# A quarter of the first weights taken straight from f32, and the latents' reciprocal moved to ScalarE, in an attention and expert kernel

## The chip, the cores and the metric

One Trainium2 chip, 8 cores: core c works on half c % 2 of sequence c // 2 (2048 tokens of 1024). No data passes between cores. The metric is the time of one execution on the device in microseconds, that of the slowest core.

## What is computed

The reference, cut to what matters:

```python
Q, K, V = x @ wq, x @ wk, x @ wv                      # 16 heads of 64
local = softmax(Q K^T / 8 over a window of 256) V
GQ = x @ wgq                                          # 8 latent heads of 64
GK, GV = pool64(x @ wgk), pool64(x @ wgv)             # 64 latents
rem = softmax(GQ GK^T / 8, causal by chunk) GV @ r_out_w
out = sigmoid(Q . gl) * local + sigmoid(Q . gr) * rem
x = layernorm(x + out @ w_out)
# 8 experts, top 2 of softmax(router + 0.1 * language weights)
h = gelu(x @ w1[e] + b1[e]); y = h @ w2[e] + b2[e]    # 1024 -> 4096 -> 1024
x = layernorm(x + sum of top_p * y)
```

## The kernel before

Every engine has a program of its own (`tensor_program` and so on), and the order on each is written out by hand with semaphores. Work has two parts.

**Attention.** The 2048 tokens are done in two halves of 1024. For each half: transposes, keys, queries and values; then `latent(b)` with two stretches of 512 tokens (m = 2b, 2b + 1), then `local(b)`, 16 heads for each of 8 tiles of 128 tokens, into which the output projection, layer norm and router of earlier tiles are woven. In a latent stretch there are four pieces p of 128 latent columns (two heads each). For a piece TensorE does `lat_queries` (L451, into bank p), ScalarE copies them (`lat_query_copy`, L1513), TensorE does `lat_scores` (L457, bank 4 or 5), ScalarE the Exp (`lat_exp`, L1520), VectorE the mask (`lat_mask`, L863), TensorE `lat_values` (L465): the sums of the exponentials, by a matmul with a block of ones, into bank 6 and the values into bank 7. VectorE takes the reciprocal of the sums and multiplies (`lat_norm`, L869) into `latT`. The next piece's `lat_values` waits for that product (`v_lat`), since there is one pair of banks. After piece 3, `lat_out` (L474) multiplies `latT` with `r_out_w` in banks 0 to 3.

**Expert layers.** Tokens are put into blocks of 128 by expert. Experts are ranked by their number of blocks; group g of 8 belongs to the expert of rank g and has 5 slots of one block. An expert with over 5 blocks puts the others into free slots of later groups; such a slot is `foreign` and must have its expert's weights loaded again. Slots 3 and 4 of group 1 and slots 1 to 4 of groups 2 to 7 may be foreign; whether one is, only the data say, so the DMA is always issued, with row numbers out of bounds (it then moves nothing) where the slot isn't. In a group TensorE does the first layer for all 5 slots (L781, weights `w1A`, four quarters c of 2 MB in bf16) and then the second layer for all 5 (L809, weights `w2B`, four quarters).

Weights come as f32 from the host. For `w1`, GpSimd casts all of it during attention: 128 DMAs `cast(i)` (L1669) of 512 KB bf16 from `w1` to the DRAM tensor `w1s`, two in flight at a time. `CA` gives the numbers of casts after which the queue turns to a `scatter(b, i)` (L1704): eight indirect DMAs, one after another, which write token numbers into the lists of experts when `v_vi` says that VectorE has the places; one cast is put behind each. For `w2` no cast is made ahead: `own_second(gr, c, k)` fetches 1 MB pieces straight from f32 into bf16 `w2B`, 16 to a group, and SyncE stores the four quarters of the first `NST` = 6 groups to `w2s` for foreign slots of later groups.

The order on GpSimd's queue in group gr: for slots j = 1 to 4 and quarters c: `first_weights(slot j, c)` (L1778; only if foreign; waits until TensorE is done with the quarter in slot j - 1), then `own_second(gr, j - 1, c)`. Then the token numbers of the next group (`ids`). In the second layer, for j = 0 to 4: `second_bias`; then for c = 0 to 3 `second_weights(slot j + 1, c)` (L1784; waits until TensorE is done with quarter c in slot j), and behind c = 0 of slots j = 0 to 3 `own_first(gr + 1, j)` (L1731), quarter j of the next group's `w1A` from `w1s`. `tokens` follow slot 1, the `first_biases` slot 2. TensorE's first layer waits per quarter on `d_wA[c]` (own weights) and in foreign slots on `d_fA[c]`; the second layer on `d_wB[c]` and `d_fB[c]`.

SyncE's queue in a group: four stores of `w2B` quarters, each when its quarter has landed, and then five stores of results to `ys`.

The rows of `w1s` for the expert of a group are in `wh`, those of foreign slots in `wi`, and those of `w2s` in `w2i`; `whf` has the row numbers of the f32 tensors in 16 pieces.

Of the kernel before, what the change touches and what calls it, by code (L numbers as in the profile page):

```python
# [10 lines left out]
BF16 = mybir.dt.bfloat16  # L11
# [27 lines left out]

NP0 = 60  # L40
NP1 = 108

CA = (46, 103, 120)
# [31 lines left out]
def build_program():  # L75
# [36 lines left out]
    w1s = nc.dram_tensor("w1s", [NE * 4 * 128, 8192], BF16).ap()  # L112
    w2s = nc.dram_tensor("w2s", [NE * 4 * 128, 8192], BF16).ap()
# [6 lines left out]
    with es:  # L120
# [123 lines left out]
        w2i = sbf("w2i", [128, 4 * NSLOT], I32)  # L244
# [52 lines left out]
        d_ws = sem("d_ws")  # L297
        d_fA = [sem(f"d_fA{i}") for i in range(4)]
# [35 lines left out]
        s_le = sem("s_le")  # L334
        s_ex = sem("s_ex")
# [49 lines left out]


# [3 lines left out]
        def tensor_program(t):  # L390
# [428 lines left out]
        def vector_program(v):  # L819
# [49 lines left out]
            def lat_norm(own, m, p):  # L869
                z = 4 * m + p  # L870
                v.wait_ge(t_ll, z + 1)
                v.reciprocal(rc[:, :], PB[6][:, :]).then_inc(v_own, 1)  # L872
                own += 1
                v.wait_ge(v_own, own)
                if p == 0 and m >= 1:
                    v.wait_ge(t_rem, 4 * m)
                v.tensor_tensor(latT[:, p * 512:(p + 1) * 512], PB[7][:, :], rc[:, :],
                                ALU.mult).then_inc(v_lat, 1)
                return own
# [342 lines left out]
            v.tensor_scalar(whb[:, 0:8], perm[:, :], 512.0, cst[:, C_P:C_P + 1], ALU.mult, ALU.add)  # L1222
# [117 lines left out]
            v.tensor_scalar(t40[:, :], exf[:, :], 512.0, -FAR, ALU.mult, ALU.add)  # L1340
            v.tensor_scalar(hom[:, :], ess[:, :], 512.0, -FAR, ALU.mult, ALU.add).then_inc(v_own, 1)
# [12 lines left out]
            for c in range(4):  # L1354
# [149 lines left out]
        def scalar_program(s):  # L1504
# [552 lines left out]
```

## Time and profile before

| | us |
|---|---|
| timed runs, median of 3 (lowest, highest) | 2409.91 (2409.35, 2429.34) |
| profiled execution, its own time | 2426.51 |
| span of its slowest core, 7 | 2425.0 |
| spans of cores 0 to 3 | 2374.2, 2396.4, 2371.8, 2400.3 |
| spans of cores 4 to 6 | 2396.5, 2412.2, 2402.9 |
| attention, up to the last scatter's first DMA, core 7 | 0 to 914 |
| expert layers, core 7 | 958 to 2337 |
| gathers, last layer norm and output, core 7 | 2337 to 2425 |

The profile is of one execution; each core has its own span and its own granted TensorE clock. PE is TensorE's matmuls, DVE is VectorE, ACT is ScalarE, POOL is GpSimd, SP is SyncE. A DMA's time to landing is from its issue to its last semaphore update. "DMA share" is the mean busy share of the core's 16 DMA engines in a stretch.

### The profile page before, as it was taken

To read this page: it belongs to the slowest core of one execution; us is meant where nothing else is said; L and a number is where in the kernel's file an instruction comes from. 1 tells how busy PE (TensorE), PEld (TensorE's weight loads), DVE (VectorE), ACT (ScalarE), POOL (GpSimd) and SP (SyncE) were. 2 spreads that over 40 slices of the span, in tenths; PEclk is the share of its full clock that TensorE was granted. 3 is DMA by queue.
4 is the path that set the end of the run, shared out by engine and by line. 5 is a ranking of instruction groups with operands and counts; after the bars stand their busy time and mean duration, and the time that the engine had idled before them with its cause. 6 is when DMAs were issued, how large, how long until landed. Compare 5 with 4: busy or idle time off the path is not lost.

```text
span 2425.0 us, 43069 instructions; the slowest of 8 cores (2371.8 to 2425.0 us)
## 1 busy us (share of the span) xinstructions
PE 1968.3 (81%) x16985; PEld 1293.3 (53%) x16985; DVE 779.9 (32%) x1603; ACT 449.1 (19%) x813; POOL 684.8 (28%) x780
## 2 busy tenths in 40 slices
PE   2796687798478761999989899899999999999950
PEld 1342254453145441957838549549649659559420
DVE  3235544443653433334203113103113113113125
ACT  0001244400034330201202102102102102002016
POOL 2110000200001115221344344244344344344242
PEclk9897666699666665999999988788788788788865
DMA  9989999999999963997957759658759657457448
GB/s 189 175 169 152 130 139 140 141 147 131 113 120 138 140 119 122 227 268 168 231 197 154 217 159 186 176 168 178 207 158 179 192 167 126 124 158 120 174 128 332
DMA packets 105203, 403.60 MB, mean 166 GB/s; under 512 B 42096, under 2 KB 44464, under 8 KB 93616
## 3 DMA queue, kind: packets, MB, share of 16 engines
q0 software_dynamic: 81584, 274.59, 64.3%
q1 hardware_dynamic: 23424, 126.25, 14.9%
q8 instruction: 141, 2.31, 0.4%
q14 instruction: 54, 0.44, 0.1%
HBM read 893.87 MB, written 168.03 MB: 438 GB/s over the span
## 4 chain that ended last, share of the span: by engine, by line
PE 66%; DMA 16%; DVE 7%; issue 6%; ACT 3%; POOL 2%; DVEq 0%; SPq 0%; ACTq 0%; POOLq 0%
PE ps L809 24%; PE ps L781 22%; DMA w1A<-w1s,wi 5%; PE ps L568 3%; PE ps L437 3%; DMA xb<-x_comb 3%; DVE rc L872 2%; PE ps L596 2%; PE ps L516 2%; DMA w2B<-ys,yi 2%; DMA w2B<-w2s,w2i 2%; PE ps L480 1%; PE ps L423 1%; DMA W<-wv_s 1%; DMA idtab<-KT 1%
## 5 line engine op out<-in xcount | busy, mean ns | idle before, releaser
L781 PE MATMUL ps<-xTs,w1A 128*128 128x128 bf16 x10240 | 653.9, 233 | 41.3 <-DMA w1A<-w1s,wi 22.9
L781 PEld LDWEIGHTS ps<-xTs,w1A 128*128 128x128 bf16 x10240 | 645.9, 105 | 47.6 <-issue 46.6
L809 PE MATMUL ps<-w2B,hT 128*128 128x512 bf16 x2560 | 650.5, 424 | 22.1 <-DVE yst L1474 13.2
L809 PEld LDWEIGHTS ps<-w2B,hT 128*128 128x128 bf16 x2560 | 270.3, 106 | 394.8 <-issue 316.4
L1624 ACT ACTIVATE hT<-ps 128x512 bf16<-128x512 f32 x320 | 191.0, 597 | 1096.2 <-DVE ps L1458 1095.0
L1458 DVE TENSOR_TENSOR ps<-ps,b1s 128x512 f32<-128x512 f32 x320 | 223.8, 700 | 457.1 <-PE ps L781 452.5
L1474 DVE TENSOR_TENSOR yst<-ps,b2s 128x512 f32<-128x512 f32 x80 | 51.5, 686 | 539.8 <-PE ps L809 539.8
L1674 POOL DMA_DIRECT2D w1s<-w x128 | 63.5, 496 | 542.9 <-DMA w1s<-w 535.1
L1787 POOL DMA_INDIRECT w2B<-w2s,w2i x104 | 102.9, 989 | 293.1 <-PE ps L809 280.9
L1579 ACT ACTIVATE Pt<-ps 128x384 bf16<-128x384 f32 x256 | 122.8, 488 | 256.7 <-PE ps L516 256.6
L1780 POOL DMA_INDIRECT w1A<-w1s,wi x104 | 102.7, 988 | 236.4 <-PE ps L781 224.3
L1738 POOL DMA_INDIRECT w2B<-w,whf x128 | 126.6, 989 | 35.8 <-issue 35.8
L532 PE MATMUL ps<-V,Pt 128*128 128x65 bf16 x768 | 80.5, 224 | 47.5 <-DVE Pt L913 40.4
L913 DVE TENSOR_TENSOR Pt<-Pt,maskT_s 128x256 bf16<-128x256 bf16 x224 | 64.4, 291 | 163.7 <-ACT Pt L1579 162.4
L516 PE MATMUL ps<-QT,KT 64*128 64x128 bf16 x768 | 110.5, 269 | 3.1 <-DVE comb L887 3.1
L532 PEld LDWEIGHTS ps<-V,Pt 128*128 128x128 bf16 x768 | 61.3, 121 | 91.9 <-issue 80.0
L1772 POOL DMA_INDIRECT b2s<-b,b2i x40 | 39.6, 991 | 211.0 <-DVE yst L1474 199.5
L568 PE MATMUL ps<-wo_t,combT 128*128 128x512 bf16 x256 | 90.2, 494 | 7.1 <-DVE lg L964 7.1
L423 PE MATMUL ps<-xT,W 128*128 128x512 bf16 (+1 forms) x320 | 68.9, 371 | 1.3 <-DVE xT L835 1.2
L437 PE MATMUL ps<-W,xT 128*128 128x512 bf16 x288 | 66.0, 391 | 4.8 <-DMA W<-wv_s 4.8
L1709 POOL DMA_INDIRECT idtab<-tokid_s,vi x32 | 33.4, 1044 | 126.6 <-DMA idtab<-tokid_s,vi 99.0
L516 PEld LDWEIGHTS ps<-QT,KT 64*128 64x128 bf16 x768 | 52.9, 110 | 23.6 <-issue 4.1
(233 smaller groups left out, 1434.2 us busy)
## 6 DMA issues: line engine op xcount, KB each, us to landing
w1s<-w POOLq DMA_DIRECT2D x128, 512.0 KB, 9.7
w2s<-w2B SPq DMA_DIRECT2D x24, 2048.0 KB, 12.6
ys<-yst SPq DMA_DIRECT2D x40, 512.0 KB, 2.7
xb<-x_comb POOLq DMA_DIRECT2D x42, 256.0 KB, 27.6
x_t<-x_comb SPq DMA_DIRECT2D x16, 512.0 KB, 11.3
x1s<-x_t SPq DMA_DIRECT2D x16, 512.0 KB, 10.1
w1A<-x1s SPq DMA_DIRECT2D x4, 2048.0 KB, 18.0
out<-w1A SPq DMA_DIRECT2D x16, 512.0 KB, 7.3
```

What stands on the lines that cost most here:

```text
L437: ins = t.matmul(bank[:, :], xT[:, kc * 1280 + pos * 128:kc * 1280 + pos * 128 + 128], W0[:, kc * 1024 + nh * 512:kc * 1024 + nh * 512 + 512],
L516: ins = t.matmul(PB[u % 3][:, c * 128:(c + 1) * 128], KT[po:po + 64, (h // 2) * 1280 + pos * 128:(h // 2) * 1280 + pos * 128 + 128], QT[po ...
L532: ins = t.matmul(PB[3 + gp % 2][:, (h - first) * 65:(h - first) * 65 + 65], Pt[u % 4][:, c * 128:(c + 1) * 128], V[:, pos * 1040 + h * 65: ...
L568: ins = t.matmul(PB[6 + nh][:, :], combT[:, kc * 128:(kc + 1) * 128], wo_t[:, kc * 1024 + nh * 512:kc * 1024 + nh * 512 + 512], start=(kc ...
L781: ins = t.matmul(PB[q % 4][:, fq * 128:(fq + 1) * 128], w1A[:, c * 8192 + (f8 * 8 + kc) * 128: c * 8192 + (f8 * 8 + kc) * 128 + 128], xTs[ ...
L809: ins = t.matmul(PB[bank + nh][:, :], hT[j][:, f * BT + u * 128: f * BT + u * 128 + 128], w2B[:, c * 8192 + f8 * 1024 + nh * 512: c * 8192 ...
L1458: v.tensor_tensor(PB[q % 4][:, :].rearrange("p (f c) -> p f c", c=BT), PB[q % 4][:, :].rearrange("p (f c) -> p f c", c=BT), b1s[j][:, 4 * ...
L1579: s.activation(Pt[u % 4][:, :], PB[u % 3][:, 0:384], AF.Exp, scale=0.125).then_inc(s_ex, 1)
L1624: s.activation(hT[j][:, q * 4 * BT:(q + 1) * 4 * BT], PB[q % 4][:, :], AF.Gelu).then_inc(s_gelu, 1)
L1738: g.indirect_dma_start(w2B[:, c * 8192 + k * 2048:c * 8192 + (k + 1) * 2048], None, w2_rows, bass.IndirectOffsetOnAxis(ap=whf[:, n:n + 1], ...
L1780: g.indirect_dma_start(w1A[:, c * 8192:(c + 1) * 8192], None, w1s, bass.IndirectOffsetOnAxis(ap=wi[:, c * NSLOT + sl:c * NSLOT + sl + 1], ...
L1787: g.indirect_dma_start(w2B[:, c * 8192:(c + 1) * 8192], None, w2s[0:gr * 512, :], bass.IndirectOffsetOnAxis(ap=w2i[:, c * NSLOT + sl:c * N ...
```

## The change

Two parts. In the latent stretches, ScalarE computes the reciprocal as Exp(-Ln(sum)) (`lat_over`) into one of two buffers (`rc` and half of `x1Tf`), VectorE only multiplies, and pieces alternate between the bank pairs 6, 7 and 0, 1. In the expert layers, only three quarters of `w1` are cast ahead (96 casts). Quarter 3 is fetched by `own_first` in four pieces from f32, and SyncE stores it for the first 6 groups as a fifth quarter in `w2s`, ahead of the four of `w2B`. A foreign slot takes quarter 3 from there (`first_weights`, c = 3), after a wait on the new semaphore `d_w1s`; `own_first(gr + 1, 3)` has that wait too, since it overwrites the quarter that is being stored.

```diff
-CA = (46, 103, 120)
+LVB = (6, 0)
+CA = (42, 84, 92)
+NCAST = 96
...
-    w1s = nc.dram_tensor("w1s", [NE * 4 * 128, 8192], BF16).ap()
-    w2s = nc.dram_tensor("w2s", [NE * 4 * 128, 8192], BF16).ap()
+    w1s = nc.dram_tensor("w1s", [NE * 3 * 128, 8192], BF16).ap()
+    w2s = nc.dram_tensor("w2s", [NST * 5 * 128, 8192], BF16).ap()
...
+        rcs = (rc[:, :], x1Tf[:, 0:512])
...
             def lat_values(m, p):
                 z = 4 * m + p
                 t.wait_ge(v_lm, z + 1)
-                if z >= 1:
-                    t.wait_ge(v_lat, z)
-                t.matmul(PB[6][:, :], onesbd[:, :], eP[z % 2][:, :], start=True, stop=True)
-                t.matmul(PB[7][:, :], GVbd[:, p * 128:(p + 1) * 128], eP[z % 2][:, :],
+                if z >= 2:
+                    t.wait_ge(v_lat, z - 1)
+                if p % 2 == 1:
+                    t.wait_ge(s_gq, z - p + 2)
+                t.matmul(PB[LVB[p % 2]][:, :], onesbd[:, :], eP[z % 2][:, :], start=True, stop=True)
+                t.matmul(PB[LVB[p % 2] + 1][:, :], GVbd[:, p * 128:(p + 1) * 128], eP[z % 2][:, :],
                          start=True, stop=True).then_inc(t_ll, 1)
...
-                        t.wait_ge(d_wA[c], 16 * (g + 1))
+                        t.wait_ge(d_wA[c], (16 if c < 3 else 64) * (g + 1))
...
-            def lat_norm(own, m, p):
+            def lat_norm(m, p):
                 z = 4 * m + p
-                v.wait_ge(t_ll, z + 1)
-                v.reciprocal(rc[:, :], PB[6][:, :]).then_inc(v_own, 1)
-                own += 1
-                v.wait_ge(v_own, own)
+                v.wait_ge(s_lrc, z + 1)
                 if p == 0 and m >= 1:
                     v.wait_ge(t_rem, 4 * m)
-                v.tensor_tensor(latT[:, p * 512:(p + 1) * 512], PB[7][:, :], rc[:, :],
+                v.tensor_tensor(latT[:, p * 512:(p + 1) * 512], PB[LVB[p % 2] + 1][:, :], rcs[z % 2],
                                 ALU.mult).then_inc(v_lat, 1)
...
                     lat_mask(m, 0)
                     lat_mask(m, 1)
-                    own = lat_norm(own, m, 0)
                     lat_mask(m, 2)
-                    own = lat_norm(own, m, 1)
+                    lat_norm(m, 0)
                     lat_mask(m, 3)
-                    own = lat_norm(own, m, 2)
-                    own = lat_norm(own, m, 3)
+                    for p in range(1, 4):
+                        lat_norm(m, p)
...
+            def lat_over(m, p):
+                z = 4 * m + p
+                s.wait_ge(t_ll, z + 1)
+                s.activation(rcs[z % 2], PB[LVB[p % 2]][:, :], AF.Ln).then_inc(s_lls, 1)
+                s.wait_ge(s_lls, z + 1)
+                s.activation(rcs[z % 2], rcs[z % 2], AF.Exp, scale=-1.0).then_inc(s_lrc, 1)
...
                     lat_query_copy(m, 3)
+                    lat_over(m, 0)
                     lat_exp(m, 2)
+                    lat_over(m, 1)
                     lat_exp(m, 3)
+                    lat_over(m, 2)
+                    lat_over(m, 3)
...
             def own_first(gr, c):
-                g.indirect_dma_start(w1A[:, c * 8192:(c + 1) * 8192], None, w1s,
+                if c < 3:
+                    g.indirect_dma_start(w1A[:, c * 8192:(c + 1) * 8192], None, w1s,
...
+                for k in range(4):
+                    n = (4 * c + k) * NE + gr
+                    g.indirect_dma_start(w1A[:, c * 8192 + k * 2048:c * 8192 + (k + 1) * 2048], None, w1_rows,
+                                         bass.IndirectOffsetOnAxis(ap=whf[:, n:n + 1], axis=0),
+                                         bounds_check=bc_wf, oob_is_err=False).then_inc(d_wA[c], 16)
...
             def first_weights(sl, c):
                 g.wait_ge(t_h, 8 * (sl - 1) + 2 * (c + 1))
+                if c == 3:
+                    gr = min(sl // SG, NST)
+                    g.wait_ge(d_w1s, 16 * min(sl // SG + 1, NST))
+                    g.indirect_dma_start(w1A[:, c * 8192:(c + 1) * 8192], None, w2s[0:gr * 640, :],
...
-            for c in range(1, 4):
+            for c in range(1, 3):
                 own_first(0, c)
+            g.wait_ge(v_wh, 2)
+            own_first(0, 3)
...
                             g.wait_ge(t_h, 8 * last + 2 * (j + 1))
+                            if j == 3:
+                                g.wait_ge(d_w1s, 16 * min(gr + 1, NST))
                             own_first(gr + 1, j)
...
                 if gr < NST:
+                    y.wait_ge(d_wA[3], 64 * (gr + 1))
+                    y.dma_start(w2s[(5 * gr + 4) * 128:(5 * gr + 4) * 128 + 128, :],
+                                w1A[:, 3 * 8192:4 * 8192]).then_inc(d_w1s, 16)
                     for c in range(4):
                         y.wait_ge(d_wB[c], 64 * (gr + 1))
```

The rest of the diff fits the row numbers and bounds to it: 384 rows of `w1s` and 640 of `w2s` to an expert or group, and a fifth block of 40 in `w2i`.

## Rows read from the trace of the kernel before

**Rows 1.** The page: engines' busy time, and the software DMA queue's packets, MB, share.

```profile
PE 1968.3 (81%) x16985; PEld 1293.3 (53%) x16985; DVE 779.9 (32%) x1603; ACT 449.1 (19%) x813; POOL 684.8 (28%) x780
...
q0 software_dynamic: 81584, 274.59, 64.3%
```

**Rows 2.** The view of the cores: span and mean granted TensorE clock.

```profile
core 5: 2412.2 us, clock 0.813
...
core 7: 2425.0 us, clock 0.799
```

**Rows 3.** Timeline of the first latent stretch (start us, us, ..., idle before and releaser).

```profile
205.95 3.61 PE L453 MATMUL ps<-xT,W 128*128 128x512 bf16 x16 [1.32 <-DVE GVbd L1127]
...
213.98 0.60 ACT L1518 ACTIVATE GQT<-ps 128x512 bf16<-128x512 f32 x1 [1.29 <-PE ps L453]
...
217.55 0.58 PE L470 MATMUL ps<-eP,onesbd_s 128*128 128x512 bf16 x1 [3.45 <-DVE latT L877]
...
218.66 3.36 DVE L872 RECIPROCAL rc<-ps 128x512 f32<-128x512 f32 x1 [0.93 <-PE ps L471]
...
233.80 8.92 PE L480 MATMUL ps<-ro_t,latT 128*128 128x512 bf16 x32 [4.41 <-DVE latT L877]
```

**Rows 4.** GpSimd: the line of the casts, and the timeline at the last scatter.

```profile
L1674 POOL DMA_DIRECT2D w1s<-w x128: 486/486/544, 169.3 to 886.7; - x128
...
913.98 1.05 POOL L1709 DMA_INDIRECT idtab<-tokid_s,vi  x1 [26.71 <-DVE vi L1068]
```

**Rows 5.** Windows of first-layer halves, groups 6, 5, 1, and group 6 of core 5.

```profile
1990.00:2076.00 86.00, 86.00 (x1311) 85.85 (x1309) 30.92 (x46) 23.29 (x39) 37.63 (x38) 0.81 0.67 113
...
1813.00:1902.00 89.00, 87.21 (x1316) 86.35 (x1314) 31.09 (x46) 23.29 (x39) 37.60 (x38) 0.81 0.93 203
...
1116.00:1202.00 86.00, 77.66 (x1311) 76.31 (x1309) 31.00 (x45) 23.18 (x39) 30.68 (x31) 0.96 0.97 202
...
2022.00:2096.00 74.00, 74.00 (x1318) 73.59 (x1316) 30.93 (x45) 23.29 (x39) 37.59 (x38) 1.00 0.76 131
```

The columns are: stretch and its length, busy us (count) of PE, PEld, DVE, ACT and POOL, granted clock, DMA share, GB/s.

**Rows 6.** Groups of ScalarE's instructions, shapes apart (busy us, mean ns, idle before).

```profile
L1540 ACT ACTIVATE combT<-x_t,ln_s 128x1024 bf16<-128x1024 f32 x16 | 18.4, 1148 | 46.0 <-DVE ln_s L951 46.0
...
L1525 ACT ACTIVATE eP<-ps 128x512 bf16<-128x512 f32 x16 | 9.5, 593 | 15.4 <-PE ps L462 15.4
...
L1511 ACT ACT_TABLE_LOAD x1 | 1.3, 1283 | 193.6 <-PE ps L445 193.6
```

**Rows 7.** Fetches: the w2 pieces of group 6, the w1 quarters issued in group 5.

```profile
L1738 POOL DMA_INDIRECT w2B<-w,whf x16: 986/990/990, 1996.0 to 2061.1; - x16
...
DMA to landing us min/median/max: 6.0/6.1/6.6
...
L1732 POOL DMA_INDIRECT w1A<-w1s,wh x4: 990/991/993, 1907.9 to 1966.3; - x4
...
DMA to landing us min/median/max: 9.1/9.8/9.9
```

**Rows 8.** Timeline of group 0: TensorE, and SyncE's four stores of w2B.

```profile
979.96 10.88 PE L781 MATMUL ps<-xTs,w1A 128*128 128x128 bf16 x192 [2.05 <-DMA w1A<-w1s,wh]
...
1046.78 62.32 PE L809 MATMUL ps<-w2B,hT 128*128 128x512 bf16 x288
...
998.14 58.86 SPq L1913 DMA_DIRECT2D w2s<-w2B  x4
```

**Rows 9.** The chain that ended last, in groups 1 and 5 (start us, us, what).

```profile
1257.93 10.39 DMA w2B<-w2s,w2i
...
1959.67 21.16 PE ps L809 x80
```

**Rows 10.** TensorE's waits, 935 to 1300 us (in total, times, longest).

```profile
PE ps L809 <- DMA w2B<-w2s,w2i: 5.3, 1, 5.3
```

**Rows 11.** GpSimd's timeline in the second layer of group 5.

```profile
1966.33 0.99 POOL L1732 DMA_INDIRECT w1A<-w1s,wh  x1 [0.27 <-issue]
1967.59 0.99 POOL L1787 DMA_INDIRECT w2B<-w2s,w2i  x1 [0.27 <-issue]
```

More of the change, by code:

```diff
@@ L243, in build_program @@
         wi = sbf("wi", [128, 4 * NSLOT], I32)
-        w2i = sbf("w2i", [128, 4 * NSLOT], I32)
+        w2i = sbf("w2i", [128, 5 * NSLOT], I32)
         wh = sbf("wh", [128, 4 * NE], I32)
@@ L297, in build_program @@
         d_ws = sem("d_ws")
+        d_w1s = sem("d_w1s")
         d_fA = [sem(f"d_fA{i}") for i in range(4)]
@@ L334, in build_program @@
         s_le = sem("s_le")
+        s_lls = sem("s_lls")
+        s_lrc = sem("s_lrc")
         s_ex = sem("s_ex")
@@ L1220, in vector_program @@
             v.wait_ge(v_own, own)
-            v.tensor_scalar(whb[:, 0:8], perm[:, :], 512.0, cst[:, C_P:C_P + 1], ALU.mult, ALU.add)
+            v.tensor_scalar(whb[:, 0:8], perm[:, :], 384.0, cst[:, C_P:C_P + 1], ALU.mult, ALU.add)
             v.tensor_scalar(whb[:, 8:16], perm[:, :], 2048.0, cst[:, C_P4:C_P4 + 1], ALU.mult, ALU.add).then_inc(v_own, 1)
@@ L1339, in vector_program @@
             v.tensor_scalar(b1i[:, :], exf[:, :], 128.0, cst[:, C_P:C_P + 1], ALU.mult, ALU.add)
-            v.tensor_scalar(t40[:, :], exf[:, :], 512.0, -FAR, ALU.mult, ALU.add)
-            v.tensor_scalar(hom[:, :], ess[:, :], 512.0, -FAR, ALU.mult, ALU.add).then_inc(v_own, 1)
+            v.tensor_scalar(t40[:, :], exf[:, :], 384.0, -FAR, ALU.mult, ALU.add)
+            v.tensor_scalar(hom[:, :], ess[:, :], 640.0, -FAR, ALU.mult, ALU.add).then_inc(v_own, 1)
             own += 1
@@ L1353, in vector_program @@
                 v.tensor_scalar(wi[:, c * NSLOT:(c + 1) * NSLOT], t40[:, :], 128.0 * c, None, ALU.add)
-            for c in range(4):
+            for c in range(5):
                 ins = v.tensor_scalar(w2i[:, c * NSLOT:(c + 1) * NSLOT], hom[:, :], 128.0 * c, None, ALU.add)
@@ L1654, in gpsimd_program @@
             bc_b2 = g.to_reg(NE - 1)
-            bc_w = g.to_reg(NE * 512 - 1)
-            bc_p = [g.to_reg(max(gr, 1) * 512 - 1) for gr in range(NE)]
+            bc_w = g.to_reg(NE * 384 - 1)
+            bc_p = [g.to_reg(max(gr, 1) * 640 - 1) for gr in range(NST + 1)]
             bc_wf = g.to_reg(NE * 2048 - 1)
@@ L1669, in cast @@
             def cast(i):
[L1670 to L1671 removed]
+                e, c, k = i // 12, (i // 4) % 3, i % 4
+                r = (3 * e + c) * 128
                 if i >= 2:
@@ L1711, in scatter @@
                                          bounds_check=bc_list, oob_is_err=False).then_inc(d_ids, 16)
-                    if i is not None:
+                    if i is not None and i + n - 8 * b < NCAST:
                         cast(i + n - 8 * b)
@@ L1779, in first_weights @@
                 g.wait_ge(t_h, 8 * (sl - 1) + 2 * (c + 1))
+                if c == 3:
+                    gr = min(sl // SG, NST)
+                    g.wait_ge(d_w1s, 16 * min(sl // SG + 1, NST))
+                    g.indirect_dma_start(w1A[:, c * 8192:(c + 1) * 8192], None, w2s[0:gr * 640, :],
+                                         bass.IndirectOffsetOnAxis(ap=w2i[:, 4 * NSLOT + sl:4 * NSLOT + sl + 1], axis=0),
+                                         bounds_check=bc_p[gr], oob_is_err=False).then_inc(d_fA[c], 16)
+                    return
                 g.indirect_dma_start(w1A[:, c * 8192:(c + 1) * 8192], None, w1s,
@@ L1786, in second_weights @@
                 g.wait_ge(t_s2, 4 * NSUB * (sl - 1) + 4 * (NSUB - 1) + c + 1)
-                g.indirect_dma_start(w2B[:, c * 8192:(c + 1) * 8192], None, w2s[0:gr * 512, :],
+                g.indirect_dma_start(w2B[:, c * 8192:(c + 1) * 8192], None, w2s[0:gr * 640, :],
                                      bass.IndirectOffsetOnAxis(ap=w2i[:, c * NSLOT + sl:c * NSLOT + sl + 1], axis=0),
                                      bounds_check=bc_p[gr], oob_is_err=False).then_inc(d_fB[c], 16)
-            g.wait_ge(d_cast[0], 16 * 64)
-            g.wait_ge(d_cast[1], 16 * 64)
+            g.wait_ge(d_cast[0], 8 * NCAST)
+            g.wait_ge(d_cast[1], 8 * NCAST)
             g.wait_ge(v_tab, 1)
```

13 lines of the change are left out of this document (6 added, 7 removed).

## The prediction

> **What bounds the kernel now.** I read the page first [rows 1]. TensorE is busy 81% of 2425.0 us and no other engine is near that. Then the view of the cores [rows 2]: the time is that of the slowest core, core 7, at a mean granted clock of 0.799; core 5, whose low clock falls into attention and not into the expert layers, is 13 us shorter. All sums below are of core 7 in this execution (2426.51 us, of which 2425.0 are span). The three timed runs have a median of 2409.91, so 16.6 us less, and I carry a difference found on core 7 over one to one.
>
> The timeline of one of the four latent stretches comes next [rows 3]. It runs from the first projection of latent queries (205.95) to the first `lat_out` matmul (233.80), 27.85 us. The reader is to see that TensorE waits 3.45 us for `latT` before it may write the next sums, that VectorE's next reciprocal (3.36 us) starts 0.93 us after that pair, and so that each of the later three pieces takes 5.4 us: reciprocal 3.36, multiply 0.7, two matmuls and the hand-overs. One bank pair and one engine make a ring.
>
> Then GpSimd's queue [rows 4]. The 128 casts go out from 169.3 to 886.7, one in 5.6 us with what stands between them; `scatter(3)` follows at 913.98, after a wait of 26.7 us for VectorE. So the casts bound nothing today, but attention could become only some 20 us shorter before they did (26.7 less the landing of the last).
>
> Last the expert layers, 957.8 to 2337, in which TensorE is nearly always busy. The windows over the first-layer halves of groups [rows 5] show where the slack is: in group 6, whose weights aren't stored, DMA is busy 0.67 of 86 us; in groups 1 and 5, with four stores of 2 MB each, 0.97 and 0.93. DMA is close to being the bound wherever anything is stored.
>
> **The latent stretch.** The reciprocal (16 of 3.36 us) leaves VectorE; ScalarE gets Ln and Exp, and sums and values alternate between two bank pairs. Ln of 128x512 isn't in the trace. The nearest row is Exp from PSUM to 128x512, 593 ns; the upper bound is the 1148 ns of a Square of twice the elements; less than 0.5 us is excluded by the rows of either shape [rows 6]. I take 0.6 for each, 0.1 between them. The 128x1 Ln and Exp of the layer norm already alternate under the single table load of the attention part (the load at L1511 is its only one), so no load is added. From the fourth query copy (213.98 to 214.58 in rows 3) ScalarE's order is over0 1.3, exp2 0.6, over1 1.3, exp3 0.6, over2 1.3, over3 1.3, which ends at 221.0. TensorE and VectorE add about 1.0 us where over2 and over3 wait for masks and norms, then the last multiply 0.7 and 0.3 of hand-over: `lat_out` starts at 223.0 instead of 233.8. Saved: 10.8 in one stretch, 43 in four. With 1.15 us for each of the eight operations it is 6.4, 26 in all; without the 1.0 us of waits it is 12, 47 in all. The further waits (`s_gq` for the second pair) are long met. What is late next is ScalarE itself.
>
> **The casts.** 96 at 5.6 us each [rows 4] would be out by 169 + 538 = 707; the last four are tied to the third scatter and its `vi`, a quarter of the second attention half ahead of the fourth. Attention then ends near 870, so the 43 us arrive whole; with 128 casts some 20 of them would not. Casts run at the old density up to there, so I count nothing for thinner DMA traffic in attention.
>
> **What a piece of DMA costs in the expert layers.** The nearest rows are those of the same forms [rows 7]. An f32 fetch of 1 MB into bf16 lands after 6.1 us alone in group 6, and 16 of them fill 0.67 x 86 = 57.6 us, so 3.5 us each: four in a row land after 2.6 + 4 x 3.5 = 16.6 us. A bf16 fetch of a quarter lands after 9.1 to 9.9, say 9.5. The change adds 7.1 us to one quarter in each of eight groups. A 2 MB store costs, from rows 5, (0.93 x 89 - 57.6) / 4 = 6.3 us of all DMA engines.
> The Trainium skill (HBM Reference, Specifications) gives about 358 GB/s to a core when both of a pair stream, by which 4.2 MB would take 11.7 us; the trace has 14 (3.5 us for 1.05 MB, 300 GB/s). By the page the next two terms would be some 15 us smaller together. The trace has the duration, so I keep it.
>
> **Group 0.** Here the fetches are back to back. TensorE enters quarter 3 of the first slot at 979.96, having waited 2.05 us for that quarter [rows 8]; it now lands 14 instead of 6 us after quarter 2, so TensorE starts 8 us later. The same queue then owes 16 fetches of w2: the last of the four stores is issued at 998.14 + 58.86 - 0.3 = 1056.7, when the last quarter of w2B has landed, and TensorE needs it at 1046.78 + 3/4 of 14 = 1057.3. No slack: that landing moves by 8 and by the added store of w1A (6.3), to 1071, the need only to 1065. Together +14, at least +8 if the store finds room.
>
> **The fetch of quarter 3 for the next group.** It is issued in the second layer, at slot j = 3, ahead of `second_weights(slot 4, 1..3)` in the same queue. In the chain of group 1 such a DMA, which moves nothing (the 274.59 MB of the software queue in rows 1 are used up without it: casts, w1 and w2 fetches 67.1 each, x and attention weights 23.6, tokens and biases 32.2, the last gathers and small tables 17.4), lands only 10.39 us after its issue, behind the fetch, [rows 9] and TensorE stands 5.3 us for it [rows 10]. In group 5 the pair is issued at 1966.33 and 1967.59 [rows 11] and lands near 1976.2 (at most 9.9 after the first, rows 7); TensorE enters quarter 1 of slot 4 at 1959.67 + 21.16 - 4.2 = 1976.6 (rows 9, a quarter is 4.2 at this clock), so 0.4 us are free. The same reading gives slacks of 0 in groups 1 and 2, 2.2, 2.5 and 1.3 in groups 3, 4 and 6. A fetch that is 7.1 us longer therefore costs 7.1, 7.1, 4.9, 4.6, 6.7, 5.8: 36 us. The three more issues (1.27 us apart) run beside the transfer; if they did not, 4 more each. Group 7's own quarter 3 is the last; for it there is no foreign load behind that matters. A core with full clock in these groups, as core 5, should be bound in slot 3 first, behind quarter 2, and have some 4 us of slack in slot 4: its term would be 18, an estimate. Bounds: 0 (the queue lets empty DMAs pass) and 43.
>
> **The added stores.** Five of them stand in groups with foreign waits (1 to 5), 6.3 us of DMA each. They are issued on SP behind the last `ys` of the previous group, about 2 us into the group, when the w2 fetches haven't begun. Idle DMA time in the windows of rows 5 is 2.6 us in group 1 and 6.2 in group 5, so between 0 and 6.3 us each is exposed. I take 4 for group 1 and 2 for each of the others, 12; bounds 0 and 31. The wait on `d_w1s` stops GpSimd's whole queue (`own_second`, `first_weights`, then `ids`), but is first asked for at the end of slot 0, 14 to 17 us into the group, when a store that takes 6.3 alone and started at 2 is done; if it takes twice that, still 0, and at three times 4 us. The fifth `w2i` operation and the new bounds cost nothing that can be seen (VectorE is ahead of the scatters there).
>
> **Sum:** -43 + 14 + 36 + 12 = +19 on core 7, so 2409.9 + 19 = 2429 us, 0.8% more.
>
> **Rivals.** (a) The fetch and stores are hidden and only the latent gain shows: the empty foreign DMAs find the queue free, as one does with nothing ahead of it, and the stores use the idle share. Then -43 + 8 + 4 = -31, 2379 us. For it: the share of 0.67 where nothing is stored. Against it: the 10.39 us of rows 9. It decides if the longer fetch is fully landed 4 us before slot 4's second quarter. (b) DMA is the bound everywhere: stores all exposed, each longer fetch charged whole. -43 + 14 + 43 + 31 = +45, 2455 us. It decides where the DMA share of a first-layer half reaches 1.0 from its first slices; group 1 (0.97) and the cores with full clock, whose halves take 74 us when free at a share of 0.76 (last row of rows 5), are near it. This is the one that ends clearly slower. (c) ScalarE's 32 added operations lie on the path at 1.15 us each; the gain is 26, the rest as forecast: +36, 2446 us.
>
> **Chances.** My case 0.43 (its own range 2410 to 2442), (a) 0.22, (b) 0.23, (c) 0.07, something between or beyond 0.05. The range reaches (a)'s and (b)'s times nearly: 2386 to 2458. A difference under 1% (24 us) can't be told from no change. Faster by over 1% is most of (a): 0.19. Slower by over 1% is (b), (c) and the upper part of mine: 0.39. Within 1%: 0.42.
>
> **What would show it.** Four latent stretches of about 17 us instead of 28; casts over by 810; `vi` of the last scatter at 870. In group 0 a wait of about 8 us before the first slot's last quarter. In the second-layer halves of groups 1 to 6 a wait of 5 to 12 us in slot 4 that the profile puts down to `w2B<-w2s,w2i`; landings of about 17 us for the f32 quarter; the first-layer halves of groups 1 to 5 longer by 2 to 4 us, with DMA share near 0.97. I am wrong if slot 4 shows no wait (then rival a), if halves of the first layer grow by 6 or more (b), or if the stretches stay above 20 us (c).

## The result, and the profile after

In some executions of either kernel one die (four cores) is slower than the other at a lower granted clock, as cores 4 to 7 are in [rows 2]; the comparison leaves those executions out. The changed kernel takes 1.0093 times the time of before (95% interval 1.0069 to 1.0118): 0.9% more, which is within the 1% that I can tell from no change, though the interval lies above 1. On the 2409.91 us of before that is 2432; forecast were 2429. The profiled execution took 2423.3 us, with a span of 2421.7 on its slowest core, which is now core 2. I compare cores 0 to 3, whose mean granted clock is 0.848 to 0.852 in both profiles.

The page and the view of the cores, after:

```profile
PE 1874.8 (77%) x16985; PEld 1239.7 (51%) x16985; DVE 727.3 (30%) x1588; ACT 467.6 (19%) x845; POOL 692.3 (29%) x772
...
q0 software_dynamic: 84016, 257.80, 60.4%
...
L821 PE MATMUL ps<-w2B,hT 128*128 128x512 bf16 x2560 | 576.9, 387 | 75.6 <-DMA w2B<-w2s,w2i 60.3
```

```profile
core 2: 2421.7 us, clock 0.848
core 3: 2407.7 us, clock 0.848
...
core 7: 2353.2 us, clock 0.857
```

Against [rows 1] VectorE is busy 53 us less, ScalarE 18 more. The thing to see is in the third line: TensorE stands idle 60.3 us for second-layer weights; on the same core 2 it was 28.2 before (shown below, at the fetch alone).

**Latents.** Timeline of the first stretch on core 2 (start us, us, ..., idle before and releaser), to be read against [rows 3]:

```profile
207.19 3.61 PE L462 MATMUL ps<-xT,W 128*128 128x512 bf16 x16 [1.32 <-DVE GVbd L1134]
...
215.17 0.38 PE L482 MATMUL ps<-eP,onesbd_s 128*128 128x512 bf16 x1
...
215.71 0.59 ACT L1538 ACTIVATE rc<-ps 128x512 f32<-128x512 f32 x1
...
216.39 0.63 ACT L1540 ACTIVATE rc<-rc 128x512 f32<-128x512 f32 x1
...
218.90 0.58 PE L482 MATMUL ps<-eP,onesbd_s 128*128 128x512 bf16 x1 [2.46 <-DVE latT L886]
...
223.95 2.29 PE L492 MATMUL ps<-ro_t,latT 128*128 128x512 bf16 x5 [2.35 <-DVE latT L886]
```

Ln and Exp take 0.59 and 0.63 us, and the stretch is 223.95 - 207.19 = 16.76 us instead of 27.85. TensorE still waits 2.46 us for `latT` in the middle, so ScalarE's order is what the stretch now follows.

**The casts.** Core 2: the line of the casts, then GpSimd's timeline at the last scatter, against [rows 4]:

```profile
L1693 POOL DMA_DIRECT2D w1s<-w x96: 488/488/547, 170.4 to 813.2; - x96
```

```profile
827.13 0.98 POOL L1728 DMA_INDIRECT idtab<-tokid_s,vi  x1 [2.53 <-DMA idtab<-tokid_s,vi]
881.09 1.00 POOL L1728 DMA_INDIRECT idtab<-tokid_s,vi  x1 [52.98 <-DVE vi L1075]
```

The queue is 53 us ahead of VectorE where it was 26.7 ahead. The last scatter comes 33 to 43 us earlier on cores 0 to 3 (core 2: 914.3 to 881.1) and the first expert matmul 28 to 41 us.

**The second layer.** Group 1 on core 2, before and after: GpSimd's and TensorE's timeline at slot 4. Before:

```profile
1284.53 0.99 POOL L1732 DMA_INDIRECT w1A<-w1s,wh  x1 [0.30 <-issue]
1285.82 0.99 POOL L1787 DMA_INDIRECT w2B<-w2s,w2i  x1 [0.30 <-issue]
...
1293.52 6.53 PE L809 MATMUL ps<-w2B,hT 128*128 128x512 bf16 x16 [2.91 <-DMA w2B<-w2s,w2i]
```

After:

```profile
1268.53 0.99 POOL L1759 DMA_INDIRECT w1A<-w,whf  x1 [0.30 <-issue]
...
1272.42 0.99 POOL L1759 DMA_INDIRECT w1A<-w,whf  x1 [0.30 <-issue]
1273.72 0.99 POOL L1821 DMA_INDIRECT w2B<-w2s,w2i  x1 [0.30 <-issue]
...
1285.72 5.84 PE L821 MATMUL ps<-w2B,hT 128*128 128x512 bf16 x16 [9.04 <-DMA w2B<-w2s,w2i]
```

The same step in the chain that ended last (start us, us, what), as [rows 9]:

```profile
1273.72 11.87 DMA w2B<-w2s,w2i
...
1454.29 11.76 DMA w2B<-w2s,w2i
```

The reader is to see the distance from the first issue of quarter 3 to the moment at which TensorE goes on: 1293.52 - 1284.53 = 9.0 us before, 1285.72 - 1268.53 = 17.2 after. Forecast were 9.5 and 16.6. The DMA on which TensorE waits carries nothing; it stands behind the fetch, and lands 17.06 us after the fetch's first issue (1273.72 + 11.87 - 1268.53). The Trainium skill (DMA: Bandwidth & Descriptors, Two DMAs through the same engine are not ordered) says that within one queue of one DMA engine descriptors start in order, but are pipelined. The trace agrees: the DMA without data, issued 5.2 us after the first piece, lands only 11.87 us later.

**Halves of the groups.** From the first matmul of one half to the first of the next, in us, each core's eight groups summed:

| core | experts begin | first layer | of it group 0 | second layer |
|---|---|---|---|---|
| 0 | 955.6 to 923.0 | 718.6 to 759.0 | 110.7 to 118.6 | 611.9 to 650.9 |
| 1 | 959.5 to 918.3 | 736.5 to 742.4 | 113.3 to 118.2 | 612.5 to 659.2 |
| 2 | 956.7 to 928.2 | 715.6 to 750.0 | 112.0 to 119.7 | 614.2 to 653.4 |
| 3 | 960.5 to 924.4 | 732.7 to 737.8 | 111.5 to 117.8 | 619.3 to 658.2 |

Means: -34.6, +21.5 (6.7 in group 0, 14.8 in the others), +41.0. The second layer costs more than attention gives. The first layer grew unevenly: 40.4 and 34.4 us on cores 0 and 2, 5.9 and 5.1 on cores 1 and 3. Windows of the first-layer halves of groups 0, 1 and 6, core 2 after (columns as in [rows 5]):

```profile
928.20:1047.90 119.70, 85.70 (x1312) 80.75 (x1313) 29.77 (x44) 24.58 (x40) 30.88 (x32) 0.81 0.99 234
1117.40:1213.70 96.30, 83.13 (x1313) 79.04 (x1311) 30.84 (x45) 23.29 (x39) 30.79 (x31) 0.89 0.98 215
...
2030.00:2110.80 80.80, 76.85 (x1202) 70.80 (x1200) 27.34 (x40) 21.98 (x37) 37.20 (x38) 0.96 0.66 110
```

DMA is at 0.98 to 0.99 where there are stores, and at 0.66 where there are none.

**Group 0.** On core 7, where TensorE has few other stops there (its waits, 920 to 1025 us: total, times, longest; against [rows 8]):

```profile
PE ps L793 <- DMA w1A<-w,whf: 7.6, 1, 7.6
PE ps L793 <- issue: 5.9, 5, 2.1
```

The wait for the f32 quarter was forecast at 8. On cores 0 to 3, which set the time, no row names such a wait: TensorE's idle time there is 4.5 us at most for the bf16 quarters, and 29 to 36 us for which the profile shows no cause.

### The profile page after: what moved, and what is told of

Its sections match the earlier page's. It is cut to its first block, busy times and chain, and to the rows that moved or that the text cites. A ratio compares the mean times of both kernels' runs of the same rounds, so it can differ in the third digit from the quotient of the medians.

```text
span 2421.7 us, 43114 instructions; the slowest of 8 cores (2353.2 to 2421.7 us)
## 1 busy us (share of the span) xinstructions
PE 1874.8 (77%) x16985; PEld 1239.7 (51%) x16985; DVE 727.3 (30%) x1588; ACT 467.6 (19%) x845; POOL 692.3 (29%) x772
## 4 chain that ended last, share of the span: by engine, by line
PE 56%; DMA 19%; issue 11%; DVE 5%; POOL 4%; ACT 3%; DVEq 0%; another core or an unknown queue 0%; SPq 0%; ACTq 0%; POOLq 0%
PE ps L793 20%; PE ps L821 17%; DMA w1A<-w1s,wi 7%; PE ps L580 4%; DMA w2B<-w2s,w2i 3%; DMA xb<-x_comb 3%; PE ps L446 3%; PE ps L608 2%; DMA w2B<-ys,yi 2%; PE ps L528 2%; PE ps L492 2%; DMA W<-wv_s 1%; DMA idtab<-KT 1%; ACT Pt L1598 1%; PE ps L439 1%
## 5 line engine op out<-in xcount | busy, mean ns | idle before, releaser
L793 PE MATMUL ps<-xTs,w1A 128*128 128x128 bf16 x10240 | 630.9, 225 | 108.0 <-issue 66.2
L793 PEld LDWEIGHTS ps<-xTs,w1A 128*128 128x128 bf16 x10240 | 609.3, 101 | 128.0 <-issue 125.8
L821 PE MATMUL ps<-w2B,hT 128*128 128x512 bf16 x2560 | 576.9, 387 | 75.6 <-DMA w2B<-w2s,w2i 60.3
L821 PEld LDWEIGHTS ps<-w2B,hT 128*128 128x128 bf16 x2560 | 252.5, 100 | 393.3 <-issue 111.0
L1693 POOL DMA_DIRECT2D w1s<-w x96 | 47.9, 499 | 399.7 <-DMA w1s<-w 399.7
L1814 POOL DMA_INDIRECT w1A<-w1s,wi x78 | 77.3, 992 | 192.7 <-PE ps L793 192.7
L580 PE MATMUL ps<-wo_t,combT 128*128 128x512 bf16 x256 | 93.5, 509 | 7.1 <-DVE lg L971 7.1
```

Of the source, the lines that this page charges most:

```text
L580: ins = t.matmul(PB[6 + nh][:, :], combT[:, kc * 128:(kc + 1) * 128], wo_t[:, kc * 1024 + nh * 512:kc * 1024 + nh * 512 + 512], start=(kc ...
L793: ins = t.matmul(PB[q % 4][:, fq * 128:(fq + 1) * 128], w1A[:, c * 8192 + (f8 * 8 + kc) * 128: c * 8192 + (f8 * 8 + kc) * 128 + 128], xTs[ ...
L821: ins = t.matmul(PB[bank + nh][:, :], hT[j][:, f * BT + u * 128: f * BT + u * 128 + 128], w2B[:, c * 8192 + f8 * 1024 + nh * 512: c * 8192 ...
L1814: g.indirect_dma_start(w1A[:, c * 8192:(c + 1) * 8192], None, w1s, bass.IndirectOffsetOnAxis(ap=wi[:, c * NSLOT + sl:c * NSLOT + sl + 1], ...
```

## The experiments

Each kernel is the kernel before or after with one edit. Where no ratio is given, there are too few comparable executions for an interval: I give those times, beside the range of the comparable ones of before, and read the profile. "First-layer sum" and "second-layer sum" are the columns of the table above for that run, on cores 0 to 3.

**Latents alone** (`lat_over`, two bank pairs; 128 casts, weights as before).

```diff
 CA = (46, 103, 120)
+LVB = (6, 0)
```

> The latent part alone: Exp(-Ln) on ScalarE and two bank pairs, all 128 casts as before. Theory (the casts cap the gain): each latent stretch is 11 us shorter, but the last cast still leaves near 880 us, so the last scatter starts near 888 instead of 914 and the kernel is 20 to 28 us faster than before (ratio 0.989 to 0.992). Rival (the casts don't cap it, they speed up or the scatter doesn't wait for them): the whole 35 to 40 us of the changed kernel's attention, ratio 0.984 or less. Expert layers as before under both.

Times 2387.98 and 2395.27 beside 2402.20 to 2421.92 of before. The stretches are 16.8 us, as in the changed kernel, and GpSimd's timeline on core 2 reads

```profile
886.17 1.04 POOL L1726 DMA_INDIRECT idtab<-tokid_s,vi  x1 [4.42 <-DMA idtab<-tokid_s,vi]
887.20 0.54 POOL L1691 DMA_DIRECT2D w1s<-w  x1
889.49 1.05 POOL L1726 DMA_INDIRECT idtab<-tokid_s,vi  x1 [1.75 <-DMA idtab<-tokid_s,vi]
```

The wait for VectorE is gone: the last scatter now directly follows the last cast. It comes at 889 to 897 us on cores 0 to 3 instead of 913 to 916, 16 to 27 us earlier, where the full change gets 33 to 43. Second-layer halves of groups 1 to 6 stay at 76 to 81. More executions, on another chip:

> The latent part alone once more (128 casts as before), in more rounds, for an interval. Stretches 16.8 us, last scatter at 889 to 897 us, second-layer halves as before. Theory: 20 to 25 us less than the kernel before, ratio 0.990 (0.987 to 0.993). Rival (the earlier start of the experts is given back, since the casts' last stores or the first fetches are late): ratio 0.996 or more.

0.9901 (0.9851 to 0.9952). The latent part alone comes out 1% below the kernel before and clearly below the changed kernel. The rival's 0.996 lies just outside the interval, but part of what it says is seen: the first-layer sums, which this edit doesn't touch, were 12.8 us longer in the mean of cores 0 to 3 in the first of these two profiles and 24.4 in the second.

**Weights alone** (all the rest of the change: quarter 3 from f32, stores, 96 casts; the latent part as before).

```diff
-CA = (46, 103, 120)
+CA = (42, 84, 92)
+NCAST = 96
```

> The weights part alone: 96 casts, quarter 3 from f32 and stored; reciprocal on VectorE as before. Theory (queue order): +40 us in the second-layer halves, +7 in group 0, +5 to 20 in the first-layer halves, nothing gained in attention: ratio 1.022 to 1.028. Rival (thinner casts give something back in attention, so the parts aren't additive): attention ends 5 us or more earlier than before and the ratio is under 1.020.

1.0252 (1.0178 to 1.0326). The last scatter stays at 912 to 918, since VectorE's old stretches set it: fewer casts alone give nothing. Second-layer sums 656 to 665 on cores 0 to 3 (+44). So 1.0093 is made of two parts of opposite sign. They add up to 1.5% and not 0.9: the 96 casts are worth something only beside the shorter stretches, where the last scatter comes 15 us earlier than with the latent part alone. The rival's bound of 1.020 lies inside the interval, but attention does not end earlier, as it would have to.

**The fetch for the next group alone** (kernel before; quarter 3 from f32 for groups 1 to 7, in the old place; no store, 128 casts).

```diff
             def own_first(gr, c):
+                if c == 3 and gr >= 1:
+                    for k in range(4):
...
+                    return
```

> The kernel before with only the f32 fetch of quarter 3 for groups 1 to 7 in place of the bf16 one, at its old place in the queue; no store, 128 casts, group 0 as before. Theory (the longer fetch ahead of the foreign loads): the second-layer halves of groups 1 to 6 grow by 6 to 8 us each, 40 us in all on cores with full clock, first-layer halves as before; ratio 1.016. The prediction's own term of 18 for a core with full clock: ratio 1.007. Rival (the growth in the changed kernel came from the stores' traffic or its earlier start): halves as before, ratio 1.00.

One comparable time, 2438.67, beside 2415.56 to 2419.37: 0.9% more where 1.6% were expected, and one time is little. The profile is clearer. Second-layer sums 657 to 664, +46 with nothing else changed, first-layer sums +2. TensorE's waits on core 2, 1230 to 2200 us; the second line is the kernel before, 1250 to 2230:

```profile
PE ps L809 <- DMA w2B<-w2s,w2i: 58.5, 13, 10.1
```

```profile
PE ps L809 <- DMA w2B<-w2s,w2i: 28.2, 8, 5.6
```

**Half of that fetch** (the changed kernel; in groups 1 to 7 only two of the four pieces, so half of the quarter's columns aren't fetched and keep older numbers).

```diff
-                for k in range(4):
+                for k in range(4 if gr == 0 else 2):
```

> The changed kernel, all of it in its place, except that in groups 1 to 7 only the first two of the four pieces of the f32 quarter are fetched (columns 4096 to 8191 of that quarter of w1A keep the first group's numbers), so that the transfer behind which slot 4's foreign loads stand takes about 2.6 + 2 x 3.5 = 9.6 us, as the bf16 quarter did. Stores, casts, latents and group 0 stay as changed. Theory A (the length of that transfer is the term): second-layer halves back to 76 to 81 us, sums 610 to 620 on cores 0 to 3; first-layer sums as in the changed kernel, 738 to 759; what is left is attention -36, group 0 +6 and the stores' 0 to 15: ratio to the kernel before 0.985 to 0.993. Rival (issuing from GpSimd, its wait on the store, or the added store's traffic makes the second-layer halves longer): halves stay at 84 to 88, ratio 1.005 or more. Between them: 80 to 84.

Second-layer sums 612 to 618: the whole term of 41 us is gone, with the stores and the wait on `d_w1s` in place. Half the pieces are half the issues too, so this run doesn't part the length of the transfer from the 1.3 us that each issue takes. Windows of group 2's second-layer half on core 2, changed kernel and then this one:

```profile
1391.70:1479.40 87.70, 72.60 (x332) 32.06 (x330) 6.55 (x10) 0.60 (x1) 36.84 (x37) 0.94 0.59 161
```

```profile
1381.50:1461.70 80.20, 72.62 (x332) 32.18 (x330) 6.55 (x10) 0.60 (x1) 34.73 (x35) 0.96 0.56 163
```

TensorE is busy equally long; 7.5 us of idle time went. The times, 2396.32 and 2398.59 beside 2406.41 to 2424.37, are some 0.6% below the median of before, less than the 0.7 to 1.5% expected: first-layer sums, 737 to 761, are 26 us above before in the mean, where 6 to 21 were allowed for, and the experts begin 32 us earlier, not 36.

**Quarter 3 behind the foreign loads** (the changed kernel, `own_first(gr + 1, 3)` issued after the fourth foreign load of its slot).

```diff
-                        if c == 0 and j < 4 and gr + 1 < NE:
+                        if c == 0 and j < 3 and gr + 1 < NE:
...
+                    if j == 3 and gr + 1 < NE:
...
+                        own_first(gr + 1, 3)
```

> The changed kernel with one step moved: the f32 fetch of the next group's quarter 3 is issued behind the fourth foreign load of slot 4, not ahead of the second. Theory (the empty foreign loads queue behind the fetch): the wait in slot 4 goes, each second-layer half of groups 1 to 6 is 6 to 9 us shorter, 36 to 45 us in all, and the kernel is about 1 to 2% faster than the changed one, ratio to the kernel before 0.99. Rival (the DMA volume is what costs): the same bytes in the same half, so the halves keep 82 to 88 us, or the fetch is late for quarter 3 of the next group's first slot; ratio stays at 1.009.

1.0019 (0.9981 to 1.0058). The second-layer sums are 597 to 604, 52 to 57 us less than in the changed kernel. But the first-layer sums of cores 1 and 3 rise to 790 and 797 (cores 0 and 2: 747 and 752). The start of group 4 on core 1: the timelines of TensorE, of GpSimd, of VectorE and of ScalarE, and a piece of the chain that ended last.

```profile
1644.38 7.31 PE L793 MATMUL ps<-xTs,w1A 128*128 128x128 bf16 x128
...
1655.18 3.34 PE L793 MATMUL ps<-xTs,w1A 128*128 128x128 bf16 x57 [3.05 <-ACT hT L1643]
```

```profile
1654.52 0.99 POOL L1799 DMA_INDIRECT b2s<-b,b2i  x1 [16.20 <-DVE yst L1481]
...
1657.03 0.99 POOL L1765 DMA_INDIRECT w2B<-w,whf  x1 [0.27 <-issue]
```

```profile
1652.45 1.29 DVE L1481 TENSOR_TENSOR yst<-ps,b2s 128x512 f32<-128x512 f32 x2 [11.82 <-DMA b2s<-b,b2i]
1653.66 2.48 DVE L1465 TENSOR_TENSOR ps<-ps,b1s 128x512 f32<-128x512 f32 x4
```

```profile
1654.44 2.39 ACT L1643 ACTIVATE hT<-ps 128x512 bf16<-128x512 f32 x4 [88.16 <-DVE ps L1465]
```

```profile
1637.33 14.96 DMA b2s<-b,b2i
```

Here too something small stands behind the fetch: the second bias of slot 4 (`second_bias`, into `b2s`). Issued at 1637.33, right behind the four pieces, it lands 14.96 us later. VectorE waits 11.82 us for it, then finishes the last results of the old group and only then adds the first bias of the new one (1653.66). ScalarE's Gelu follows at 1654.44. TensorE, which writes the first layer into four banks in turn, has filled all four with its first 128 matmuls and goes on at 1655.18. That is its third quarter, so the stop isn't a wait for quarter 3, and no row of groups 1 to 7 on cores 0 to 3 names one. GpSimd's next `second_bias` waits for the same work of VectorE (16.20 us), and the fetches of `w2` are behind it: the first starts 12.6 us into the half (1657.03 - 1644.38). In the changed kernel it is 6.2 us (1648.11 on this core, where the half begins at 1641.9). In groups 2 to 7 of cores 0 to 3 it starts 7.7 to 14.6 us into the half, against 5.9 to 6.2 in the changed kernel. How much of the 48 and 59 us that cores 1 and 3 lose this explains isn't shown: VectorE waits for the late bias on cores 0 and 2 too (64 and 61 us in all, beside 95 and 81), and their first layer is as long as in the changed kernel or 12 us shorter.

**All own fetches behind the foreign loads**, with the latent part alone and with the full change.

```diff
-                        if c == 0 and j < 4 and gr + 1 < NE:
-                            g.wait_ge(t_h, 8 * last + 2 * (j + 1))
-                            own_first(gr + 1, j)
+                    if j < 4 and gr + 1 < NE:
+                        g.wait_ge(t_h, 8 * last + 2 * (j + 1))
+                        own_first(gr + 1, j)
```

> The latent part with all 128 casts in bf16, and every fetch for the next group issued behind the four foreign loads of its slot. Theory (queue order also costs the kernel before, where TensorE stands up to 30 us per core for foreign loads of w2B): 20 to 28 us from the latents and 15 to 30 us from the second-layer halves of groups 1 to 6; ratio 0.977 to 0.985. Rival (these waits come from GpSimd's late issue and stay): as the latent part alone, 0.990.

One comparable time, 2410.69, beside 2415.56 to 2419.37, far from the 1.5 to 2.3% expected. Second-layer sums 609 to 612: only group 1 got shorter, to 73; the others keep a wait in slot 3 (5.67 us in group 2 of core 2). Here the fetch ahead of the bias is the short bf16 one: the first fetch of `w2` starts 5.8 to 7.8 us into the halves of groups 2 to 7, and the first-layer sums, 736 to 754, are in the range of the latent part alone.

> The changed kernel with every fetch for the next group issued behind the four foreign loads of its slot, quarter 3 among them. Theory: second-layer halves of groups 1 to 6 near 73 to 75 us on a core with full clock instead of 82 to 88; ratio to the kernel before 0.980 to 0.987, a little behind or ahead of the version with 128 casts by what group 0 and the stores cost (15 to 20 us) against what the casts cap (10 us). Rival (DMA volume): 1.00 or above.

2398.93 and 2401.05 beside 2415.56 to 2419.37, 0.7% less, where 1.3 to 2.0% were expected: the same picture as with quarter 3 alone (596 to 609, and 749 to 785 in the first layer, with the first fetch of `w2` 8.8 to 14.0 us into the halves).

**The four pieces spread over four slots**, in the old place and behind the foreign loads.

```diff
+                            if j < 3:
+                                own_first(gr + 1, j)
+                            own_first(gr + 1, 3, (j,))
```

> The changed kernel, with the four 1 MB pieces of the f32 quarter taken apart: piece k of it is fetched in slot k of the second-layer half, behind the bf16 quarter of that slot (slots 0 to 2) or alone (slot 3), in the old place between the first and the second foreign load. Theory A (what costs is that one slot's foreign loads stand behind 17 us of transfer, more than the slot lasts): each slot now holds at most 9.5 + 3.5 = 13 us, less than the 14.2 us of a slot, so the 5 to 11 us wait of slot 4 goes, at the price of 1 to 3 us in slots 1 to 3; second-layer halves 78 to 82 us on cores 0 to 3 (sums 610 to 630, from 651 to 659), first-layer halves as in the changed kernel (sums 738 to 759): 20 to 35 us less than the changed kernel, ratio to the kernel before 0.995 to 1.001. Theory B (the bytes cost, wherever they are asked for: the two cores of a pair share what moves): the second-layer halves get shorter and the first-layer halves of some cores longer by as much, as when the fetch was put behind the foreign loads; ratio 1.000 to 1.008. Theory C (any delay in any slot is charged): four slots with 3.5 us each, halves stay at 84 to 88.

1.0016 (0.9965 to 1.0067); second-layer sums 633 to 637, first-layer 740 to 758. Half of the term is left (+21), a little more than theory A allows.

> The same four pieces in slots 0 to 3, but the own fetch of each slot (bf16 quarter and piece) is issued behind the four foreign loads of its slot. Theory A: the second-layer halves are near 74 to 78 us (sums 597 to 610), and, since the last piece is only 3.5 us long and not 17, the next group's fourth quarter has landed before its first slot asks for it, so the 3 to 4 us wait there and the growth of the first-layer halves of cores 1 and 3 (790 to 797 when all four pieces came last) go away: first-layer sums 738 to 760, ratio 0.985 to 0.992. Theory B (the bytes cost): first-layer sums of cores 1 and 3 stay at 780 to 797, ratio 0.995 to 1.002.

0.9993 (0.9956 to 1.0030); first-layer sums of cores 1 and 3 back at 750 and 753, with the first fetch of `w2` back at 5.9 to 7.1 us into the halves, so a short last piece ahead of the bias does end the growth there. But the second-layer sums are 632 to 647 instead of 597 to 610. Core 1, group 2, GpSimd's timeline and TensorE's:

```profile
1402.84 0.99 POOL L1753 DMA_INDIRECT w1A<-w1s,wh  x1 [0.27 <-issue]
1404.10 0.99 POOL L1759 DMA_INDIRECT w1A<-w,whf  x1 [0.27 <-issue]
1405.36 1.00 POOL L1783 DMA_INDIRECT xg<-x1b,idg  x1 [0.27 <-issue]
```

```profile
1428.67 22.88 PE L821 MATMUL ps<-w2B,hT 128*128 128x512 bf16 x96 [12.20 <-DMA w2B<-w2s,w2i]
```

None of the theories had this: slot 1 ends with five token gathers, so the quarter and the piece stand with them ahead of slot 3's foreign loads, and TensorE waits 12.2 us there. From this order I read that a wait is set by all that a slot has in the queue, tokens too; no run takes the gathers away.

**The stores alone** (kernel before, six stores of `w1A`'s quarter 3 to a tensor that nobody reads, with the waits on `d_w1s`).

```diff
+                    y.dma_start(w1x[gr * 128:gr * 128 + 128, :],
+                                w1A[:, 3 * 8192:4 * 8192]).then_inc(d_w1s, 16)
```

> The kernel before with only the added stores: quarter 3 of w1A to a DRAM tensor that nothing reads, in the first 6 groups, with the two waits on its semaphore. The prediction's term: +4 us in group 1, +2 in groups 2 to 5, 0 to 6 in group 0, so 12 us, ratio 1.005. Rival (stores all exposed, or GpSimd's queue held by the wait): +31 us, 6 in each first-layer half of groups 1 to 5, ratio 1.013. Second-layer halves unchanged under both.

First-layer sums 732.4, 736.3, 726.0 and 747.4 against the table's 718.6, 736.5, 715.6 and 732.7: +14, 0, +10, +15; second-layer sums 1 longer to 9 shorter. Times 2406.15 and 2416.47 beside 2402.20 to 2421.92, no clear difference. These sums wander: with the latent part alone, which touches nothing there, they were 717 to 757, up to 22 us longer on a core. So the +10 is within what they move by themselves: the term is not shown to be other than 0, and only the full 31 is unlikely.

**Group 0 alone** (kernel before, only its quarter 3 from f32).

```diff
+                if c == 3 and gr == 0:
```

> The kernel before with only group 0's quarter 3 from f32. Prediction's term: TensorE waits about 8 us before the first slot's last quarter; first-layer half of group 0 longer by 8, and the second-layer half not; ratio 1.003. Rival (group 0 is bound by TensorE's own low clock there, so the fetch hides): under 3 us, ratio 1.000 to 1.001.

Group 0's first half is 116 to 124 us on cores 0 to 3 (before 111 to 113): +4 and +6 on cores 2 and 3, +14 and +11 on cores 0 and 1, whose later first-layer halves, untouched by the edit, are longer in this execution too. On core 5 the wait for the f32 quarter is 8.1 us; on cores 0 to 3 no row names it. Its second half stays at 69.5 to 71.1. The one comparable time, 2390.46 beside 2415.56 to 2419.37, is lower than before, though nothing in the edit can save time: a single time decides nothing here.

## Why the forecast came out near, step by step

**Latents, -43.** The stretch was forecast at about 17 and is 16.76; 0.59 and 0.63 for the operations I took at 0.6. On core 7 the fourth `lat_out` starts 40.7 us earlier (663.7 to 623.0), but the last scatter only 36.8: 3.9 us are lost between them. The same 128 output matmuls (L568, now L580) of that half take 521 ns in the mean on core 2 instead of 497, so 3 us more, which I read as more of them at the lower of the clock's two levels. The term measured -34.6 at the start of the experts. "The 43 us arrive whole" was wrong by 8.

**The casts.** Out by 813 and 807 (forecast 810), last scatter at 873 to 881 (forecast 870), and without their reduction 8 to 21 us of the gain do not arrive, 15 in the mean (forecast 20). That step held in kind; the latent part alone shows it.

**Group 0, +14.** The wait of 8 is there on cores 7 and 5 (7.6 and 7.5); on cores 0 to 3 no row shows it. The further 6 are partly so: core 5 waits 4.2 us for `w2B`, and cores 0 to 3, which set the time, pay 6.7 in all. There the first half was already 111 to 113 us long, with 25 to 33 us of stops (cores 2 and 1) for which the profile names no cause (last section). That the quarter's delay lies partly beside them is my reading, not shown. I had read core 7 only.

**Fetch for the next group, +36.** Measured +39 to +47 in the changed kernel (mean 41), +46 alone, 0 with half the pieces. The mechanism held. The size is between my 36 and the 43 of rival (b), and the waits of slot 4 (9.0, 10.6, 7.0, 4.9, 2.0 and 5.1 us on core 2) are near the forecast 5 to 12 but for the fifth. The step that failed is the aside on cores with full clock: 4 us of slack in slot 4 and a term of 18. It was such cores that set the time. They do wait in slot 3 in the kernel before, as I wrote, but slot 4 has no slack behind that: in group 2, quarter 3 is issued at 1455.75 and, by the 9.0 of group 1, has landed at 1464.8, and TensorE enters the second quarter of slot 4 at 1465.41, by the chain that ended last on core 2 before:

```profile
1449.73 15.60 PE ps L809 x64
...
1465.41 3.61 PE ps L809 x16
```

That is 0.6 us of slack, not 4. Their slot is 14.3 us long (71.3 for a half without foreign loads, by 5), less than the 17 of the fetch. By my own 18 for such cores the sum would have been -43 + 14 + 18 + 12 = +1, so 2411 us. A small slip beside it: 57.6 / 16 is 3.6 and not 3.5, which makes four pieces 16.9 us and not 16.6; the trace has 17.06.

**Stores, +12.** The store kernel gives +10 in the mean, the changed kernel +14.8 in groups 1 to 7. But that mean is of two kinds of cores: groups 1 to 5 grew by 6.7 and 5.8 us each on cores 0 and 2, and by 0.8 and 0.4 on cores 1 and 3, which have the same stores. With the latent part alone, without any added store, the whole first layer grew by 13 and 24 us in two profiles. So this term stays open: neither the 12 nor the mechanism is shown.

**Sum.** -34.6 + 6.7 + 41.0 + 14.8 + 1.5 (after the experts) = +29 over cores 0 to 3; on the slowest of them, 2400.3 to 2421.7, it is +21, and the ratio says +22. The forecast +19 had a latent term 8 too large, a group-0 term 7 too large, a fetch term 5 and a store term 3 too small. That the total comes within 3 us of 2432 is partly luck: these errors cancel in part, and the fetch term was read on core 7 at its low clock, while the cores that set the comparison run at full clock, for which I had written 18. Rival (a) falls with the waits for second-layer weights, 60 us where there were 28 (core 2); (c) falls with 0.6 us per operation. Rival (b) is not out as clearly: the fetch is charged nearly whole, and on core 0 the sign I had set for it, first-layer halves longer by 6 us or more, was met (6.7 in groups 1 to 5). Against it stand the store kernel's +10 instead of 31, the mean of 3.4 us over cores 0 to 3, and the run with half the fetch, in which the second layer got its time back with all stores in place.

## What to carry to other kernels

A DMA that moves nothing still waits its turn: before a fetch is made longer, list what stands behind it in its queue and compare the sum of one slot's transfers (gathers too) with the length of the slot, on a core with full clock. Of two edits made together, run each alone: here one was worth -1.0% and the other +2.5%. And when the fetch is moved, list again who stands behind it now: a bias that landed 15 us after its issue held up VectorE, ScalarE, TensorE and GpSimd's own next fetches in turn.

## What I had not expected

In group 0, TensorE of cores 0 to 3 stops 22 to 25 times, up to 4.1 us each and 25 to 33 us in all, where the profile shows nothing that it waits for. Waits of TensorE from about 955 to 1070 us, kernel before, cores 2 and 1:

```profile
PE ps L781 <- issue: 25.2, 25, 2.5
```

```profile
PE ps L781 <- issue: 33.1, 23, 2.6
```

Core 7 has 4.1 us of them before and 5.9 after. They lie mostly in the first slot, and are as long as, or longer than, the 22 to 25 us by which this half is longer there than on cores 6 and 7, 88.5 and 89.0 us. The load on DMA alone isn't it: its share in this half was 0.92 to 0.96 on cores 0 to 3 and 1.01 on cores 6 and 7. The Trainium skill (Runtime: NRT & Kernel Launch, Instruction fetch mechanics) says that an engine fetches its instructions through a DMA queue of its own and that the cost is mostly hidden. Whether late instructions are the cause here was not tried, and no run here shows it; it stays open.

A wait also costs behind itself: the granted clock of group 2's second-layer half is 0.94 with the long waits and 0.96 with half the fetch (the two windows above; TensorE's busy time is 72.6 us in both, so the cost is too small to be seen there), and in the latent stretch a 128x512 matmul takes 0.38 us before the 2.46 us wait and 0.58 right behind it.
